# A factorized-interaction tower with the pair products transposed and the sums over e made by matmuls

**Profile.** How to read it: one execution, slowest core, us unless ns; L and a number is a source line. 1 busy time by engine, 2 the same in 40 slices (tenths; PEclk the granted TensorE clock), 3 DMA queues, 4 the chain that set the end, 5 groups by cost and what they waited for, 6 DMA issues and landing times.

```text
span 62.3 us, 1086 instructions; the slowest of 8 cores (56.7 to 62.3 us)
## 1 busy us (share of the span) xinstructions
PE 39.0 (63%) x342; PEld 18.5 (30%) x342; DVE 30.6 (49%) x66; ACT 22.9 (37%) x161; POOL 33.4 (54%) x64
## 2 busy tenths in 40 slices
PE   0000003067991599999457596896809799999950
PEld 0000002044741134213233032211207255489910
DVE  0000000002389526567295999999999993011130
ACT  5300001011510113196239498255997964200000
POOL 1288882753577572667999334897268960000000
PEclk9999999999999955558999999999999755555555
DMA  0579999999999999999999950000000000000000
GB/s 0 54 146 272 252 245 332 284 278 350 324 358 324 343 307 316 332 322 326 336 317 307 353 209 26 0 0 5 0 0 11 0 0 0 0 0 11 0 0 0
DMA packets 4004, 10.49 MB, mean 168 GB/s; under 512 B 1048, under 2 KB 1310, under 8 KB 3870
## 3 DMA queue, kind: packets, MB, share of 16 engines
q1 hardware_dynamic: 3486, 9.89, 50.7%
q0 software_dynamic: 512, 0.53, 3.8%
HBM read 10.41 MB, written 0.00 MB: 167 GB/s over the span
## 4 chain that ended last, share of the span: by engine, by line
DMA 25%; DVE 22%; PE 18%; POOL 12%; SPq 11%; issue 6%; ACT 2%; POOLq 0%
DMA k_sb<-kblocks 25%; DVE prod L310 14%; SPq L224 8%; POOL prod L270 6%; POOL x_nat L261 5%; PE h_ps L401 4%; DVE z L319 4%; PE ring L451 3%; PE ring L426 3%; DVE z L324 2%; ACT prod L284 2%; PE ring L413 2%; PE h_ps L393 2%; PE ring L388 2%; PE turn_ps L352 1%
## 5 line engine op out<-in xcount | busy, mean ns | idle before, releaser
L310 DVE TENSOR_TENSOR prod<-ring,x_nat 128x1024 f32<-128x1024 f32 (+7 forms) x23 | 19.4, 846 | 20.5 <-PE ring L388 20.4
L388 PE MATMUL ring<-k_sb,x_turned 64*64 64x512 f32 (+7 forms) x216 | 22.9, 509 | 2.7 <-DVE prod L310 2.0
L261 POOL DMA_INDIRECT x_nat<-table,row_sb x16 | 15.4, 965 | 8.8 <-DMA k_sb<-kblocks 6.0
L284 ACT ACTIVATE prod<-prod 128x64 f32<-128x64 f32 x70 | 16.9, 243 | 4.2 <-DVE prod L310 4.1
L270 POOL TENSOR_TENSOR prod<-prod 128x64 f32<-128x64 f32 (+13 forms) x28 | 14.7, 536 | 5.9 <-DVE prod L310 4.8
L284 ACT ACTIVATION_READ_ACCUMULATOR prod<-prod 128x1 f32 x70 | 13.1, 187 | 0.0
L352 PE MATMUL turn_ps<-ident_sb,x_nat 128*64 128x64 f32 x32 | 3.4, 298 | 12.4 <-DMA x_nat<-table,row_sb 12.3
L388 PEld LDWEIGHTS ring<-k_sb,x_turned 64*64 64x64 f32 x216 | 6.8, 151 | 9.1 <-DVE prod L310 6.4
L319 DVE TENSOR_REDUCE z<-prod 128x2 f32<-128x128 f32 (+7 forms) x19 | 8.1, 426 | 0.0
L279 ACT ACTIVATE x_turned<-turn_ps 128x64 f32<-128x64 f32 x8 | 1.8, 222 | 15.0 <-PE turn_ps L352 15.0
L352 PEld LDWEIGHTS turn_ps<-ident_sb,x_nat 128*64 128x64 f32 x32 | 2.2, 178 | 16.0 <-issue 15.9
(11 more groups left out here) (23 smaller groups left out, 14.2 us busy)
## 6 DMA issues: line engine op xcount, KB each, us to landing
k_sb<-kblocks SPq DMA_DIRECT2D x14, 512.0 KB, 13.9
w_sb<-w SPq DMA_DIRECT2D x1, 1024.0 KB
k_sb<-kblocks SPq DMA_DIRECT2D x3, 256.0 KB, 5.0
w_sb<-w SPq DMA_DIRECT2D x1, 512.0 KB
x_nat<-table,row_sb POOLq DMA_INDIRECT x16, 6.8
ident_sb<-ident SPq DMA_DIRECT2D x1, 64.0 KB, 2.9
w_sb<-w SPq DMA_DIRECT2D x2, 32.0 KB
fold_sb<-fold SPq DMA_DIRECT2D x1, 32.0 KB
```

Of the source, the lines that this page charges most:

```text
L261: pool.indirect_dma_start(x_nat[:, k, :], None, table, bass.IndirectOffsetOnAxis(ap=row_sb[:, k:k + 1], axis=0)).then_inc(gathered[k], 16)
L284: nc.scalar.activation(prod[:, s, :], prod[:, s, :], ACT.Copy, accum_out=z[:, s:s + 1]).then_inc(act_sums, 1)
L310: nc.vector.tensor_tensor(prod[:, s:s + 2 * n, :].rearrange("p (j g) e -> p j g e", j=2), ring[:, at:at + 2, 0:n * E].rearrange("p j (g e) ...
L388: return nc.tensor.matmul(ring[out, at + r, start:stop], x_turned[rows, k, :], k_sb[rows, cols], start=True, stop=True)
```

**Timings so far.**

| | before |
|---|---|
| time, median of 3 | 64.05 us |
| the profiled execution's own time | 64.07 us |
| its span, slowest core | 62.3 us |
| spans of the 8 cores | 56.7 to 62.3 us |
| PE busy | 39.0 us |
| DVE busy | 30.6 us |
| ACT busy | 22.9 us |
| POOL busy | 33.4 us |
| DMA moved | 10.49 MB |

**Task.**

```python
# e: [512, 32, 64], the gathered rows; kernel: [64, 496, 64]
row_idx, col_idx = np.triu_indices(32, k=1)
p, q = e[:, row_idx, :], e[:, col_idx, :]
z = jnp.einsum('bpe,fpe,bpf->bp', p, kernel, q)
h = jnp.concatenate([z, dense_ctx], axis=1)      # 496 + 16 columns
h = jnp.maximum(h @ W_top1 + b_top1, 0.0)        # 512 x 512
h = jnp.maximum(h @ W_top2 + b_top2, 0.0)        # 512 x 256
y = h @ W_top3                                   # 256 x 1
```

**Modification.** The operands of the products are exchanged: each 64 x 64 block of K is now the operand that stays and the 64 turned samples are the one that streams, so a result has f on its partitions and the samples along the free dimension, and the multiply is by the turned rows instead of the gathered ones. The sum over the partitions is a matmul of all 128 rows whose staying operand is 128 x 32 with a column of ones for each half; its columns put a slot's two sums in two of the 32 rows of a group, and a slot is added to PSUM. The first 192 slots go three at a time (192 columns), the other 56 alone. z comes out transposed, so its turns and the sums on VectorE, ScalarE and GpSimd are gone. The gathers wait for the row numbers alone, the dense inputs and the bias of layer 1 come by one matmul of 17 rows, and the units are ordered anew.

```diff
-TILE = P // 2
-Z_TILES = -(-(SLOTS + DENSE // 2) // TILE)
-LAST_SLOTS = SLOTS - (Z_TILES - 1) * TILE
-assert Z_TILES * TILE == SLOTS + DENSE // 2
+Z_TILES = 4
+FIRST_TILES = Z_TILES - 1
+FIRST_SLOTS = FIRST_TILES * P // 2
+Q = 32
...
-TURNED_BY = [3, 5, 5, 6, 7, 8, 9, 10, 11, 12, 13, 13, 14, 14, 15, 15]
-ACT_SLOTS = [0, 2, 0, 0, 0, 2, 7, 2, 1, 9, 1, 7, 2, 2, 0, 4, 0, 5, 6, 4, 5, 5, 0, 6, 0]
-POOL_SLOTS = [0, 0, 0, 0, 0, 0, 2, 11, 13, 2, 0, 0, 2, 8, 6, 8, 4, 7, 0, 10, 11, 7, 6, 0, 0]
-FOLD_LAG = 2
-
-TILE_AFTER = [20, 21, 23]
-
-LAYER1_AFTER = [24, 24, 24]
-
-OWN_EARLY, OWN_AFTER, LAST_CUT = 2, 4, 3
+OWN = [(8, 0, 4), (15, 4, 4)]
+SUM_LAG = 2
...
+        units += [(None, m, n) for after, m, n in OWN if after == k]
+    (k, g, n), own = units[-2:]
+    return units[:-2] + [own, (k, g, n // 2 + 1), (k, g + n // 2 + 1, n // 2)]
...
+def z_place(slot):
+
+    if slot < FIRST_SLOTS:
+        group, tile = divmod(slot, FIRST_TILES)
+    else:
+        group, tile = slot - FIRST_SLOTS, FIRST_TILES
+    return tile, Q * (group % 4), 2 * (group // 4)
+
+
+def unit_sums(u):
+
+    sums, start, end = [], FIRST_SLOT[u], FIRST_SLOT[u + 1]
+    for first in range(0, FIRST_SLOTS, FIRST_TILES):
+        if start < first + FIRST_TILES <= end:
+            sums.append((first, FIRST_TILES))
+    return sums + [(slot, 1) for slot in range(max(start, FIRST_SLOTS), end)]
...
-    steps = [("turn", 0), ("turn", 1)]
-    turned = 2
+    steps, turned = [("turn", 0)], 1
     for u, (k, g, n) in enumerate(UNITS):
-        steps.append(("products", u))
-        turns = []
-        while turned < STAGES and turned < (TURNED_BY[u] if u < len(TURNED_BY) else STAGES):
-            turns.append(("turn", turned))
+        while turned <= (2 * (g + n) - 1 if k is None else k):
+            steps.append(("turn", turned))
             turned += 1
-        steps += turns
-        steps.append(("multiply", u))
-        if u:
-            steps.append(("sum", u - 1))
-        if u - FOLD_LAG in FOLDED:
-            steps.append(("folded", u - FOLD_LAG))
-        steps += [("tile", t) for t, after in enumerate(TILE_AFTER) if after == u]
-        steps += [("bias", 1)] * (LAYER1_AFTER[0] == u)
-        steps += [("layer1", t) for t, after in enumerate(LAYER1_AFTER) if after == u]
-    steps += [("folded", u) for u in FOLDED if ("folded", u) not in steps]
-    return steps + [("sum", NU - 1), ("bias", 2), ("tile", Z_TILES - 1), ("first tiles",), ("layer1", Z_TILES - 1)]
+        if u > SUM_LAG:
+            steps.append(("sum", u - SUM_LAG - 1))
+        steps += [("products", u), ("multiply", u)]
+    return steps + [("sum", NU - 3), ("sum", NU - 2), ("layer1", 0), ("sum", NU - 1), ("bias", 2), ("first tiles",), ("layer1", 1)]
...
-                if k - GATHER_BEHIND >= 3:
-                    pool.wait_ge(k_in[k - GATHER_BEHIND], 16)
                 pool.indirect_dma_start(
                     x_nat[:, k, :], None, table,
                     bass.IndirectOffsetOnAxis(ap=row_sb[:, k:k + 1], axis=0)).then_inc(gathered[k], 16)
-            for u in FOLDED:
-                s = slice(FIRST_SLOT[u] + ACT_SLOTS[u], FIRST_SLOT[u] + ACT_SLOTS[u] + POOL_SLOTS[u])
-                pool.wait_ge(prod_done, mults(u))
-                for n, half in enumerate((E // 2, E // 4)):
-                    if n:
-                        pool.wait_ge(folds_done, 2 * FOLDED.index(u) + n)
-                    nc.gpsimd.tensor_tensor(prod[:, s, 0:half], prod[:, s, 0:half], prod[:, s, half:2 * half],
-                                            ALU.add).then_inc(folds_done, 1)
...
-                    nc.scalar.activation(x_turned[:, step[1], :], turn_buf(step), ACT.Copy).then_inc(turned_out, 1)
-                if step[0] == "sum" and ACT_SLOTS[step[1]]:
-                    u = step[1]
-                    act.wait_ge(prod_done, mults(u))
-                    for s in range(FIRST_SLOT[u], FIRST_SLOT[u] + ACT_SLOTS[u]):
-                        nc.scalar.activation(prod[:, s, :], prod[:, s, :], ACT.Copy,
-                                             accum_out=z[:, s:s + 1]).then_inc(act_sums, 1)
-                if step[0] == "tile" and step[1] < Z_TILES - 1:
-                    act.wait_ge(turned, TURNS.index(step) + 1)
-                    nc.scalar.activation(z_t[:, step[1], :], turn_buf(step), ACT.Copy).then_inc(turned_out, 1)
-                if step == ("layer1", Z_TILES - 2):
-                    act.wait_ge(h1_first_done, 1)
-                    nc.scalar.activation(h1_first[:, :], h1_first_ps, ACT.Copy).then_inc(h1_first_out, 1)
+                    nc.scalar.activation(x_turned[:, step[1], :], turn_ps[:, 0:B], ACT.Copy).then_inc(turned_out, 1)
+            act.wait_ge(z_first_done, 4)
+            nc.scalar.activation(z_t[:, 0:FIRST_TILES, :], z_first_ps.rearrange("p (t b) -> p t b", b=B),
+                                 ACT.Copy).then_inc(z_first_out, 1)
+            act.wait_ge(h1_first_done, 1)
+            nc.scalar.activation(h1_first[:, :], h1_first_ps, ACT.Copy).then_inc(h1_first_out, 1)
...
-                            x_nat[:, g:g + n, :].unsqueeze(1).to_broadcast([P, 2, n, E]),
+                            x_turned[:, g:g + n, :].unsqueeze(1).to_broadcast([P, 2, n, E]),
                             ALU.mult).then_inc(prod_done, 1)
-                if step[0] == "sum" and step in DVE_SUMS:
-                    u = step[1]
-                    s = slice(FIRST_SLOT[u] + ACT_SLOTS[u] + POOL_SLOTS[u], FIRST_SLOT[u + 1])
-                    dve.wait_ge(prod_done, mults(u))
-                    nc.vector.tensor_reduce(z[:, s], prod[:, s, :], AXIS.X, ALU.add).then_inc(dve_sums, 1)
-                if step[0] == "folded":
-                    u = step[1]
-                    s = slice(FIRST_SLOT[u] + ACT_SLOTS[u], FIRST_SLOT[u] + ACT_SLOTS[u] + POOL_SLOTS[u])
-                    dve.wait_ge(folds_done, 2 * FOLDED.index(u) + 2)
-                    nc.vector.tensor_reduce(z[:, s], prod[:, s, 0:E // 4], AXIS.X, ALU.add).then_inc(dve_sums, 1)
-            dve.wait_ge(turned, len(TURNS))
-            nc.vector.tensor_copy(z_t[:, Z_TILES - 1, :], turn_buf(("tile", Z_TILES - 1))).then_inc(last_tile_out, 1)
+            dve.wait_ge(z_last_done, 4)
+            nc.vector.tensor_copy(z_t[:, FIRST_TILES, :], z_last_ps).then_inc(z_last_out, 1)
...
-            sp.dma_start(w1_sb[:, :, :], w1).then_inc(tower_in, 16)
-            sp.dma_start(z[:, SLOTS:], dense).then_inc(tower_in, 16)
+            sp.dma_start(dense_sb[:, :], dense).then_inc(w1_in, 16)
+            sp.dma_start(w1_dense_sb[:, :], w1_dense).then_inc(w1_in, 16)
+            sp.dma_start(w1_sb[:, 0:FIRST_TILES, :], w1[:, 0:FIRST_TILES, :]).then_inc(w1_in, 16)
+            sp.dma_start(w1_sb[:, FIRST_TILES, :], w1[:, FIRST_TILES, :]).then_inc(tower_in, 16)
+            sp.dma_start(halves_sb[:, :], halves_of).then_inc(tower_in, 16)
...
-                    for c in range(2):
-                        cols = slice((FIRST_SLOT[u] + c * n) * E, (FIRST_SLOT[u] + (c + 1) * n) * E)
-                        for r in range(2):
-                            last = tile(r, c, at, 0, n * E, k, cols)
+                    for m in range(n):
+                        for r, c in ((0, 0), (1, 1), (0, 1), (1, 0)):
+                            at_k = (FIRST_SLOT[u] + c * n + m) * E
+                            last = tile(r, c, at, m * B, (m + 1) * B, k, slice(at_k, at_k + E))
                 last.then_inc(products_done, 1)
 
             def tile(r, c, at, start, stop, k, cols):
 
                 rows, out = slice(r * E, (r + 1) * E), slice(c * B, (c + 1) * B)
-                return nc.tensor.matmul(ring[out, at + r, start:stop], x_turned[rows, k, :], k_sb[rows, cols],
+                return nc.tensor.matmul(ring[out, at + r, start:stop], k_sb[rows, cols], x_turned[rows, k, :],
...
+            def sums(u):
+
+                if u == 0:
+                    pe.wait_ge(select_in, 16)
+                if FIRST_SLOT[u + 1] > FIRST_SLOTS:
+                    pe.wait_ge(turned_out, STAGES)
+                pe.wait_ge(prod_done, mults(u))
+                for slot, n in unit_sums(u):
+                    tile, part, row = z_place(slot)
+                    out = z_last_ps if tile == FIRST_TILES else z_first_ps
+                    per_part = FIRST_SLOTS // FIRST_TILES // 4 if tile < FIRST_TILES else (SLOTS - FIRST_SLOTS) // 4
+                    done = row // 2 == per_part - 1
+                    last = nc.tensor.matmul(out[part:part + Q, :], select_sb[:, Q - 2 - row:2 * Q - 2 - row],
+                                            prod[:, slot:slot + n, :].rearrange("p s b -> p (s b)"),
+                                            start=row == 0, stop=done)
+                    if done:
+                        last.then_inc(z_last_done if tile == FIRST_TILES else z_first_done, 1)
+
+            def layer1_first():
+
+                pe.wait_ge(w1_in, 16 * W1_DMAS)
+                pe.wait_ge(z_first_out, 1)
```

(122 more changed lines are left out.)

**Effect.** The edit cost 24.8% of the run time.

The changed kernel takes 80.43 us (median of 4 runs, 79.86 to 81.64) against 64.31 us; the ratio is 1.248, with a 95% interval of 1.232 to 1.265. It is 16 us slower. Some executions take some per cent longer than others of the same kernel, so the lowest time stands beside the median where that matters.

The account below looks back on a forecast made before the run. Bound: a backlog of sums on VectorE, ScalarE and GpSimd. On TensorE products 19, sums 8 and turns 5.4 us from 13.5 us end near 44 to 45 us; with a 12.5 us tail, 57.5 us, range 51 to 64 us.

Parts of the forecast that it names:

- the products' term: Pair products on TensorE: 992 instructions at 19 ns, halved from 39 ns in two tiles, 19 us.
- the sums' term: Sums over e moved to TensorE: 128 x 50 ns with four groups, with the single slots about 8 us.
- Freeing the three engines: Pair-product stretch: the backlog at 36 us is summing; all of it leaves VectorE, ScalarE and GpSimd, VectorE keeping its multiplies.
- The rival: TensorE stretch: half clock under load or 32-column sums not side by side, 66 to 70 us; slower by over 1% 0.10.
- The tail: From 47 us to the end, 15.3 us before: loses about 3 us, gains two matmuls, 12.5 us.

**Why the prediction was wrong.**

The prediction was 57.5 us with 0.86 for faster; the kernel went from 64.3 to 80.4 us.

**The main cause.** The products are made in 992 instructions of 64 columns instead of 216 of up to 512, and that number alone costs about 12 to 13 us (11.9 us by the medians, 13.1 us between the lowest runs). With all else of the changed kernel kept (but the gathers' waits put back) it took 79.4 us; with K streaming in long pieces 66.1 us; and with K streaming, but in the same 992 pieces, 78.0 us. TensorE's matmul time is a small part of it: 64 pieces take 1.16 us at best and the same columns in 8 instructions 1.09 us. TensorE runs out of instructions. The page has 10 instruction packets of together 0.16 MB for it where it had 3 before. While the transfers of K fill the DMA engines, TensorE stops for up to 4.7 us at two fixed places, 254 matmul and load instructions apart, where the program has no wait, and every such stop of 1 us and more (34 in three kernels) ended 2.2 to 3.2 us after an instruction packet. On one core with the gathers' waits and without long late signals they were 2.55 and 2.50 us, and the granted clock was then 0.50 (the 1.2 GHz level) from 28 to 40 us; on a core of the kernel with long pieces there was no such stop and the clock stayed at 1.00. For the same products the first core needed 16.5 us instead of 6.3. Half of these 10.2 us are the stops and half the slower matmuls behind them; another 2.5 us were lost from there to the end at full clock. That the stop is a wait for fetched instructions is read from its place, the packets and the run with the number alone kept; no run took away the fetching by itself, and why a packet comes late while K is loaded was not shown.

The Trainium skill, "Runtime: NRT & Kernel Launch", section "Instruction fetch mechanics", says that instructions come in blocks of 16 KiB, 256 of them, by a DMA queue of the sequencer's own, and that crossing a block is mostly hidden. The size agrees (10 packets, 0.16 MB, and 254 counted instructions between stops); the hiding does not hold here, with stops of up to 4.7 us while the DMA share is 1.00. The Trainium skill, "TensorE: Matmul & The Clock Gate", section "HAM oscillation — how this bites in real kernels", tells of waits for DMA after which matmuls start at half clock; the clock of 0.50 behind the two stops agrees.

**The step that failed: the products' term.** The prediction gave the products 19 us, from 39 ns for an instruction in two tiles, halved for four. For the best blocks this was fair (1.16 us / 64 is 18 ns), but later blocks of 64 took up to 1.58 us at a clock of 1.00, and all 992 kept the slowest core's TensorE busy for 25.2 us, where the 216 before took 22.9 us. Above all the prediction had no term for getting the instructions, and so took 992 instructions in place of 216 for free.

**A second step failed: the sums' term was sized at half.** It was put at 8 us. In the changed kernel two summing instructions take 0.51 us and ten 0.84 us, so one more is 0.04 us, as the prediction had it for four tiles side by side (50 ns), but each of the two dozen groups has about 0.4 us of its own, which the prediction left out; the sums are 13.1 + 3.2 us of TensorE's busy time. Leaving 104 of the 120 out lowered the time by less than that, by 6.3 us in the kernel with small pieces and by 8.3 us with long ones (7.0 and 6.4 us between the lowest runs), since the sums also cover TensorE's wait for the copy of each turn (0.41 us). Making the sums of three units together, which thins the groups out, gave 0.4 us, for the same reason.

**The missing term is not the whole miss.** With K in long pieces and all sums the kernel still took 66.1 us (63.8 us at the lowest), no faster than the kernel before (64.7 us, 62.1 us at the lowest) and far from 57.5 us. So with the instructions for free the forecast gain would not have come either: the sums take back what the freed engines give.

**Freeing the three engines: right.** The prediction said that the backlog of sums on VectorE, ScalarE and GpSimd is what the change takes away. With the long pieces and most sums left out the kernel took 57.8 us, 6.8 us less than before (4.7 us between the lowest runs). The gain is real, and the sums on TensorE alone (8.3 us, or 6.4 us between the lowest runs) take it back. That this time is near the forecast 57.5 us is chance, as the forecast held 8 us of sums that this kernel leaves out.

**The gathers: not in the prediction's sum at all.** In the kernel before, freeing the gathers alone made 64.4 us into 69.5 us: on one die TensorE's signals reached ScalarE up to 9 us late, and that die ended at 65.3 us against 54.2 us of the other. In the changed kernel such late signals cost cores 4 to 7 two stops of 2 to 8 us each. Yet putting the waits back gave only 1.0 us (80.4 to 79.4 us, within the intervals): the median of that die fell from 76.6 to 72.2 us, but late signals then showed on two cores of the other die. Which share the gathers have in the changed kernel, and what makes the signals late, stays open.

**The rival named the wrong link.** The prediction's strongest way to the other side was 66 to 70 us by half clock because TensorE is always busy, or by sums that do not run side by side. The sums did run side by side. The clock did fall, but behind stops, not under load: from 46 to 58 us TensorE was busy all of the time at a clock of 1.00.

**The tail was shorter than forecast.** 12.5 us were allowed from the last products to the end; it took 8.3 us (69.8 to 78.1 us), as it ran near full clock where the kernel before had 0.57. The 12.5 us were also worked out from a stretch that begins too early, at 47 us: products still ran in it until 50.0 us, and the sum had them already.

```profile
48.91 1.07 PE L388 MATMUL ring<-k_sb,x_turned 64*64 64x256 f32 x8
```

This mistake, and the higher clock, made up for a part of what was missing elsewhere.

The sum, from the medians of kernels that differ by one step each: 57.8 us with neither, 8.3 us for the sums, 13.3 us for the small pieces, 1.0 us for the gathers without their waits, which is 80.4 us. Between the lowest runs it is 57.4, 6.4, 15.2 and 0.8 us, which is 79.9 us with rounding, as the lowest run of the changed kernel has it.

**What to carry to other kernels.**

Count the instructions of a change as well as its columns: when a streaming operand of 512 columns becomes eight of 64, the array's time may nearly stay and the instruction stream still grow fourfold, and here that stream was late while large transfers filled the DMA engines. A stop of TensorE can be paid twice, once as it stands and once in the slower clock behind it, as here after stops of 2.5 us. When work is moved onto TensorE to free three other engines, take the kernel without that work as a first run: it shows what the freeing is worth (here 6.8 us by the medians) before the price (8.3 us) is paid.

**What the runs showed of the hardware.**

- Stops of up to 4.7 us at fixed places of the stream, while K is loaded, that end 2.2 to 3.2 us after a packet of TensorE's instruction queue; after 45 us, with the loads over, they were at most 1.5 us (with most sums left out).
- With gathers issued one behind the other, signals of TensorE reach ScalarE up to 9 us late (17.68 to 26.68 us in the kernel before with its gathers free), on the four cores of one die and not on the other; which die differs between the comparisons. With the gathers held back in the changed kernel, waits for late signals of up to 5.5 us showed on two cores.
- Up to some 20 to 28 us, and longer where stops fell in between, a turn of four instructions takes 0.48 us and then 0.34 us, in every kernel, though the granted clock shown for the early stretch is 1.00. It takes 0.48 us again where the granted clock is 0.50 (at 29.37 us on core 4 of the changed kernel with the gathers' waits). What slows it there was not looked into.
